# The carried chunk of an attention turn, and its place in the order of three engines

### Which function is being tuned?

```python
x = x + 0.5 * _L0_ffn_ref(_layernorm(x), ...)      # two layers, ternary weights, 128 -> 512 -> 128
x = x + _L0_attn_ref(_layernorm(x), ...)           # causal, 16 heads of 64, gated by a sigmoid
x = x + 0.5 * _L0_ffn_ref(_layernorm(x), ...)
x = x + 0.5 * _L1_ffn_ref(_layernorm(x), ...)      # 8 experts, top 2, silu(x W1) * (x W3) then W2
x = x + _L1_attn_ref(_layernorm(x), ...)           # causal, 16 heads of 64
x = x + 0.5 * _L1_ffn_ref(_layernorm(x), ...)
```

### What was edited?

In a turn, TensorE works on the carried chunk before the projection of v instead of after it. ScalarE makes the chunk's high half (or the gates' exponential) before v's high half instead of after it. VectorE makes the chunk's low half (or what it does with a down, gate or route chunk) before the third maxima instead of after them; of a route chunk only the reading of the logits goes ahead, and the bias and the top two stay where they were.

```diff
 ScalarE, attention body
-                    if p is not None:
-                        v_high()
                     if kind == "turn":
                         turned_x(n, c)
                     if kind == "up":
                         hidden_high(1, n, c)
                     if kind == "gate":
                         gate_exp(c)
+                    if p is not None:
+                        v_high()
                     if s is not None:
                         exps(2)
 VectorE
-            def route(m, c):
+            def route_logits(m, c):
 
                 dve.wait_ge(s_r_ps, NCH * m + c + 1)
...
                 v_.tensor_scalar(lg, src.rearrange("p (t e) -> p t e", t=TPC), 1.0 / W_UP, None, ALU.mult
                                  ).then_inc(s_r_lg, 1)
+
+            def route_top(m, c):
+
+                lg = logits[:, TPC * c:TPC * (c + 1), :]
                 dve.wait_ge(s_r_lg, NCH * m + c + 1)
                 step(v_.tensor_tensor(lg, lg, bgate[:].unsqueeze(1).broadcast_to([P, TPC, EXPERTS]), ALU.add))
...
 VectorE, attention body
-                    if m is not None:
-                        maxima(2)
                     if kind == "turn":
                         turned_x(n, c)
                     if kind == "up":
...
                     if kind == "gate":
                         gate_one(c)
                     if kind == "route":
-                        route(n, c)
+                        route_logits(n, c)
+                    if m is not None:
+                        maxima(2)
+                    if kind == "route":
+                        route_top(n, c)
...
 TensorE, attention body
                     if z is not None:
                         project_out()
+                    filled()
                     if p is not None:
                         project_v()
-                    filled()
                     if s is not None:
                         scores(2)
```

More of the change, by code:

```diff
@@ L1650, in carried @@
                     if t == 7:
-                        route(0, 2)
+                        route_logits(0, 2)
+                        route_top(0, 2)
                     if t == 9:
@@ L1654, in carried @@
                     if t == 10:
-                        route(0, 3)
+                        route_logits(0, 3)
+                        route_top(0, 3)
                     routed(0, t - 11)
@@ L1672, in carried @@
                     if t == 3:
-                        route(1, 3)
+                        route_logits(1, 3)
+                        route_top(1, 3)
                     routed(1, t - 4)
```

### Where does the old version spend its time?

The page is one execution under the profiler, slowest core; times in us unless marked ns, Lnnn a source line. Parts: engine busy times, 40 slices in busy tenths (PEclk is TensorE's granted clock), DMA queues, the critical chain, the costliest instruction groups (busy, mean ns, idle before and its releaser), DMA issues. The chain is left out here.

```text
span 954.7 us, 33603 instructions
## 1 busy us (share of the span) xinstructions
PE 856.8 (90%) x12904; PEld 604.9 (63%) x12904; DVE 781.2 (82%) x2498; ACT 683.3 (72%) x1183; POOL 743.8 (78%) x685
## 2 busy tenths in 40 slices
PE   5889999999998878999997899999999985999994
PEld 3556666676766655776764566677767764576673
DVE  6888989988989887897775798988988897796673
ACT  5788888878886745766775778777777864566662
POOL 6779999999988756676753999888888884577762
PEclk9999999999999988999998999999999998899997
DMA  5112331332214111122111021221221222112232
GB/s 160 46 45 41 64 79 24 80 79 35 35 25 113 46 35 40 64 53 93 46 35 56 13 36 24 35 47 35 25 46 36 36 35 53 50 46 53 95 72 83
DMA packets 88703, 50.57 MB, mean 53 GB/s; under 512 B 72162, under 2 KB 78050, under 8 KB 88548
## 3 DMA queue, kind: packets, MB, share of 16 engines
q1 hardware_dynamic: 81312, 35.29, 17.1%
q0 software_dynamic: 5888, 12.07, 4.9%
q10 hardware_dynamic: 1348, 1.05, 0.3%
HBM read 22.44 MB, written 9.18 MB: 33 GB/s over the span
## 5 line engine op out<-in xcount | busy, mean ns | idle before, releaser
L818 POOL TENSOR_TENSOR arena<-arena 128x1024 f16<-128x1024 f32 x190 | 351.0, 1848 | 66.0 <-ACT arena L1014 55.4
L1339 DVE CUSTOM_DVE_ANT_0 arena<-ps,mask_qk 128x512 bf16<-128x512 f32 (+3 forms) x512 | 224.8, 486 | 44.7 <-PE ps L1885 44.1
L1006 ACT ACTIVATE arena<-ps,lift 128x1024 f32<-128x1024 f32 (+1 forms) x192 | 186.8, 973 | 69.5 <-PE ps L1931 64.9
L1921 PE MATMUL ps<-arena 64*128 64x512 f16 (+3 forms) x1536 | 149.4, 300 | 15.7 <-ACT arena L1006 12.7
L1954 PE MATMUL ps<-arena 128*128 128x65 f16 x1280 | 130.9, 195 | 11.6 <-DVE arena L1228 4.7
L869 POOL DMA_INDIRECT arena<-x_rows,arena x92 | 91.1, 990 | 57.6 <-PE ps L2127 21.2
L1954 PEld LDWEIGHTS ps<-arena 128*128 128x128 f16 x1280 | 116.5, 97 | 24.0 <-DVE arena L1228 6.4
L1955 PE MATMUL ps<-arena 128*128 128x64 f16 x1280 | 130.2, 193 | 0.0
L1956 PE MATMUL ps<-arena 128*128 128x65 f16 x1280 | 129.8, 193 | 0.0
L877 POOL DMA_INDIRECT y_rows<-arena x92 | 91.2, 991 | 43.5 <-issue 22.8
L1956 PEld LDWEIGHTS ps<-arena 128*128 128x128 f16 x1280 | 117.7, 98 | 0.0
(11 more groups left out here) (286 smaller groups left out, 2653.1 us busy)
## 6 DMA issues: line engine op xcount, KB each, us to landing
stage<-in_L_ffn_W SPq DMA_DIRECT2D x4, 1024.0 KB, 5.6
arena<-y_rows SPq DMA_DIRECT2D x14, 256.0 KB, 3.7
x_rows<-XN SPq DMA_DIRECT2D x8, 256.0 KB, 2.4
arena<-x_rows,arena POOLq DMA_INDIRECT x92, 3.0
y_rows<-arena POOLq DMA_INDIRECT x92, 2.5
stage<-in_L_attn_Wkv SPq DMA_DIRECT2D x2, 512.0 KB, 6.7
T<-arena SPq DMA_TRANSPOSE x64, 2.8
X<-in_L_attn_tokens SPq DMA_DIRECT2D x3, 256.0 KB, 5.2
```

What stands on the lines that cost most here:

```text
L818: g.tensor_tensor(PL[:, b, :, cols], P32[:, :, cols], PH[:, b, :, cols], ALU.subtract).then_inc(s_pl, 1)
L1006: a_.activation(P32[:, :, UNIT_AT[u]:UNIT_AT[u] + UNIT_W[u]], ps[:, 4:6, 0:UNIT_W[u]], ACT.Exp, bias=lift[:]).then_inc(s_ex_p, 1)
L1339: v_.tensor_tensor_reduce(masked[:, x, 0:w], ps[:, 2 + x, at:at + w], mask_qk[:, CH - w:CH], 1.0, NEG, ALU.add, ALU.max, accum_out=MX[:, i ...
L1921: mm(ps[:, 4 + x, at:at + w], keys, queries, start=(n_ == 0 and part == 0), stop=False)
```

### What were the times without the change?

| | |
|---|---|
| time, median of 3 | 956.27 us (955.61 to 956.86) |
| the profiled execution | 956.58 us, span 954.7 us |
| granted TensorE clock, mean | 0.976 |
| PE busy (matmul) | 856.8 us, 90% of the span |
| DVE busy | 781.2 us, 82% |
| POOL busy | 743.8 us, 78% |
| ACT busy | 683.3 us, 72% |
| 60 to 140 us (first attention) | PE 74.1, DVE 71.5, ACT 69.8, POOL 76.3 of 80 us |
| 680 to 740 us (second attention) | PE 59.0, DVE 53.7, ACT 46.8, POOL 51.0 of 60 us |

### Faster or slower?

The kernel now needs 0.64% more time.

The changed kernel takes 962.24 us against 955.94 us for the one before, in runs on the same chips: a ratio of 1.0064 (95% interval 1.0052 to 1.0075), slower by about 6.3 us. The forecast was 956.5 us with a range up to 959.6 us.

What follows compares the result with a forecast made beforehand. TensorE was taken to bind both attention stages, other engines close behind. Gains of about 3 us against turned-chunk losses of about 3 us and a few tenths more gave 956.5 us, no change, 80% range 953.6 to 959.6.

Steps and rivals of the forecast that it cites:

- The ceiling: Both attentions, second output waiting until VectorE has read the chunk from bank 7: at most about 7.2 us could be removed.
- the exchange: Carried turns: most of the removed wait before the second output comes back as another wait, behind later third maxima.
- The turned chunk with gamma and beta: Turn of an affine turned chunk: second output starts near 599.2 against 598.91, so 0.3 us lost.
- Up chunks: Turns with an up chunk: second output begins near 204.1 against 204.19; 8 such chunks gain 0.1 us each.
- gate chunks gain 0.2 us each: Gate turns, counted among 12 gate, down and route chunks: each gains about 0.2 us.
- the 34 turns: Turns (25 and 9) where TensorE swaps the carried chunk with the projection of v, its only change on TensorE.
- The down chunks of turns 19 and 27: Down chunks, counted among 12 gate, down and route chunks: each gains about 0.2 us.
- The five route chunks: Route chunks, counted among 12 gate, down and route chunks: each gains about 0.2 us.
- The turned chunks: 14 turned chunks in both attentions: lose 0.2 to 0.3 us each, about 3 us together; plain ones likely 0.2.
- The strongest way to the faster side: Carried turns: the 7.2 us of waits mostly vanish as VectorE fills idle time and starts next turns earlier; about 951.5 us.

### Why was the prediction wrong?

The main cause: in VectorE's new order the chunk's work stands ahead of the third maxima, for which TensorE waits, and some VectorE instructions on that way stand still while GpSimd works. The two parts that were measured alone are the gates' addition of 1 (2.3 us) and one up chunk, that of turn 32 (about 3 us). With VectorE's order alone put back the kernel took 956.66 us against 962.24 us, so 5.6 of the 6.3 us belong to VectorE's order; TensorE's and ScalarE's new order by itself gave 1.0004 (0.9993 to 1.0015) of the time before.

**What was right.** The ceiling (about 7.2 us of waits for the chunk to leave bank 7) and the exchange (the waits come back in front of the transpose of the maxima) are in the trace: TensorE's waits for the third maxima grew by 12.1 us. The turned chunk with gamma and beta that the forecast worked out was to lose 0.3 us; TensorE's wait there grew from 1.05 to 1.28 us, and the turn by 0.18 us. Up chunks were forecast to gain 0.1 us each. With only up, later down and route chunks moved, six of the eight made their turn 0.21 to 0.29 us shorter and two made it 0.15 and 0.29 us longer: 0.9 us together, or 0.11 each.

**The step that failed: that gate chunks gain 0.2 us each.** The forecast summed 12 gate, down and route chunks at 0.2 us gained each. For the four gates that is a gain of 0.8 us; they lost 2.3 us: with only the gate chunks moved, the kernel took 958.22 us against 955.89 (2.7 us by the ratio); and with all chunks moved but the addition of 1 reading PSUM instead of SBUF, it took 959.95 us against 962.24 (1.9 us by the ratios). Two of the four additions took 2.11 and 2.12 us, and all four about 0.21 us when read from PSUM. The trace of the kernel before already held this (the four additions, min/median/max in ns):

```profile
L1246 DVE TENSOR_SCALAR gates<-gates x4: 192/1300/1609, 54.8 to 139.1; 128x64 f32<-128x64 f32 x4
```

Four equal instructions lasted from 192 to 1609 ns, and each of the three long ones ended within 0.06 us of a GpSimd subtraction's end. The forecast gave the chunk no duration of its own from the rows.

The Trainium skill, page "SBUF — State Buffer", section "Who interferes with whom", says that a tensor_scalar whose operands meet certain conditions can enter a mode that takes the port pair which VectorE shares with GpSimd, that a VectorE instruction with two SBUF inputs contends with a GpSimd instruction that reads SBUF, and: "Whoever issues first gets the shared pair for the whole instruction; the other **fully blocks** (not throttle)." The traces agree on all three: 2.11 us with input and output in SBUF, behind a GpSimd instruction and up to its end, and 0.21 us with the input in PSUM in the middle of the same GpSimd instruction; a subtraction with two SBUF inputs at 2.49 us when it came 0.20 us behind GpSimd and at 0.76 us when it came 0.17 us ahead.

**A second step failed: the sum counted only the 34 turns in which TensorE's order changes.** In turn 32 there is no projection of v, but on VectorE the up chunk still moved ahead of the third maxima. The forecast left it out. With only up, later down (turns 19 and 27) and route chunks moved, turn 32 began 1.78 us earlier than before the change. In turn 33 VectorE's low half of the attention output then came just behind a GpSimd subtraction: 2.49 us instead of 0.76. That kernel took 956.26 us, no better than before; with the chunk of turn 32 put back it took 952.95 us against 955.89, a ratio of 0.9975 (0.9965 to 0.9984). So this one chunk cost about 3 us. The longer low half is 1.73 us of it, and turn 32 itself was 0.35 us longer; how the rest follows was not separated.

**Three sizes off.** The down chunks of turns 19 and 27 gained 0.38 us each, twice the forecast. The five route chunks were forecast to gain 0.2 us each; with only up, later down and route chunks moved, their turns changed by 0.03 us at most, and one turn behind them became 0.10 us shorter. The turned chunks were forecast to lose about 3 us; with them put back the changed kernel took 961.37 us, 0.9 us less, with overlapping intervals. In the second attention the three plain turned chunks moved no later turn by more than 0.02 us; in the first attention, with all chunks moved, the five plain ones (without gamma and beta) made their turns 0.02 to 0.55 us longer.

**The strongest way to the faster side**, that the waits vanish since VectorE fills idle time, is real in part: the right subset of chunks gives the 952.95 us. It did not hold for the gates, whose VectorE work is blocked itself, nor for the chunk of turn 32, whose move put another VectorE instruction behind GpSimd's.

**The range** ended at 959.6 us because the sum held only waits of a few tenths of a microsecond. A blocked instruction lasted 1.7 to 1.9 us longer than the same one unblocked (2.49 against 0.76 us, 2.11 against 0.19 us), and TensorE waited behind it.

**What stays open.** As ratios to the time before, the up, later down and route chunks with turn 32 among them gave 1.0005, the gates alone 1.0028, and the turned chunks are the 0.0006 between 1.0058 and 1.0064. That is 0.0039 of 0.0064, or 3.7 of 6.1 us. The remaining 2.4 us were not isolated: candidates are the down chunk of turn 1, which was not tried alone, and what the parts do to one another. One such effect is the clock: where TensorE had idled for 2.01 us in turn 6, the granted clock went down, to a mean of 0.78 from 93 to 97 us, against 1.00 in the same turn before the change (windows view of the kernel after; behind the stretch and its length come the busy times of PE, PEld, DVE, ACT and POOL, then the granted clock, the DMA share and GB/s):

```profile
93.00:97.00 4.00, 1.99 (x38) 1.87 (x35) 3.54 (x9) 1.03 (x3) 3.92 (x3) 0.78 0.63 149
```

and of the kernel before:

```profile
91.00:95.00 4.00, 3.58 (x80) 2.64 (x77) 3.90 (x12) 2.50 (x5) 3.92 (x3) 1.00 0.42 80
```

0.78 is a mean of the levels 2.4 and 1.2 GHz. With only the gate chunks moved TensorE idled for 2.42 us at the same place and the clock stayed at 1.00; turns 6 and 7 together were then 0.83 us longer than before, against 1.61 us with all chunks moved and 2.01 us with all but the turned chunks. If that difference is the clock's, it is 0.8 to 1.2 us of the remainder, an estimate from single traces; why the clock fell in two of the kernels and not in the third is open. In the first turns the clock also was lower (0.54 from 40 to 47 us after the change, 1.00 before), but that stretch began ahead of the first moved instruction, and kernels with the same instructions up to there differed by 1.5 us at the start of turn 5; so what turn 1 costs can't be read from single traces.

### What carries over to other kernels?

Before putting work of an engine ahead of something that the binding engine waits for, look at the longest duration of that very instruction beside its median, and at what GpSimd does at its end: a small VectorE operation with everything in SBUF can last until GpSimd's instruction ends (2.11 us against 0.19 us here), which is harmless behind the last result that others need and costly ahead of it. Reading its input from PSUM took the wait away here (0.21 us for all four additions). And judge such a reordering chunk by chunk: here one of sixteen chunks of useful kinds gave back the whole gain of the others, through a collision in the turn behind it.

### What did the runs show of the hardware?

The duration recorded for a VectorE instruction includes the time for which it is blocked: the addition of 128x64 numbers shows as 0.19 to 2.12 us, with no idle time recorded ahead of the long ones. For the low half of the attention output it was decided by which of the two engines came first, and a shift of 0.4 us (from 0.17 us ahead of GpSimd to 0.20 us behind it) was enough to turn a 0.76 us instruction into one of 2.49 us. A wait of 2.42 us left TensorE's granted clock at 1.00 in one kernel, and one of 2.01 us was followed by stretches at 1.2 GHz in another.
